# Maxima taken bank by bank, a norm's copy split over two engines, GpSimd's centring started later, and the experts' key products kept together

**Profiler page.** How to read it: one execution, slowest core, us unless ns; L and a number is a source line. 1 busy time by engine, 2 the same in 40 slices (tenths; PEclk the granted TensorE clock), 3 DMA queues, 4 the chain that set the end, 5 groups by cost and what they waited for, 6 DMA issues and landing times.

```text
span 246.7 us, 4597 instructions; the slowest of 8 cores (244.5 to 246.7 us)
## 1 busy us (share of the span) xinstructions
PE 236.7 (96%) x1833; PEld 193.3 (78%) x1833; DVE 136.4 (55%) x286; ACT 120.7 (49%) x285; POOL 52.7 (21%) x66
## 2 busy tenths in 40 slices
PE   7999999999999999999999999989999998999995
PEld 7878889888888788887887888765789887784852
DVE  0569363927146577677841677453457474358432
ACT  2168355446244666766672544963441532457210
POOL 1000610000000000019100325039909602253000
DMA  5995500000000400089389998264029969999800
GB/s 156 270 320 87 203 0 4 1 0 0 3 0 0 168 2 3 3 271 288 124 217 292 270 294 217 81 142 158 0 42 248 323 177 285 257 257 287 305 7 11
DMA packets 24037, 35.59 MB, mean 144 GB/s; under 512 B 4208, under 2 KB 10432, under 8 KB 24016
## 3 DMA queue, kind: packets, MB, share of 16 engines
q1 hardware_dynamic: 23584, 34.52, 47.9%
q10 hardware_dynamic: 432, 0.79, 1.1%
HBM read 35.24 MB, written 0.07 MB: 143 GB/s over the span
## 4 chain that ended last, share of the span: by engine, by line
PE 78%; DVE 12%; ACT 6%; issue 2%; POOL 0%; ACTq 0%; DVEq 0%; POOLq 0%
PE PS L1436 65%; PE PS L1461 9%; PE PS L2078 3%; DVE negmax L1027 2%; ACT probs L688 1%; ACT c_p L852 1%; DVE negmax L1030 1%; DVE c_pt_lo L991 1%; DVE bn L964 1%; DVE c_max L1279 1%; DVE a_qm L1350 0%; ACT gsig L757 0%; ACT c_pt_hi L631 0%; ACT a_p L913 0%; ACT gsig L763 0%
## 5 line engine op out<-in xcount | busy, mean ns | idle before, releaser
L991 DVE TENSOR_TENSOR kst<-PS,kst 64x512 fp32r<-64x512 f32 x32 | 22.0, 688 | 23.3 <-ACT kst L631 22.7
L631 ACT ACTIVATE kst<-PS 64x512 fp32r<-64x512 f32 x32 | 18.9, 592 | 13.2 <-PE PS L1436 12.7
L688 ACT ACTIVATE probs<-PS,negmax 128x512 f32<-128x512 f32 x32 | 21.6, 686 | 6.2 <-DVE negmax L1030 6.2
L1027 DVE TENSOR_REDUCE negmax<-PS 128x1 f32<-128x1024 f32 x16 | 19.2, 1219 | 2.0 <-PE PS L1436 2.0
L573 POOL CAST gwv_hi<-gwv 128x512 fp32r<-128x512 f32 x4 | 2.4, 606 | 78.8 <-DMA gwv<-in_L_attn_Wv 78.8
L1436 PE MATMUL PS<-wkv_hi,ct_hi 128*128 128x512 f32 x48 | 19.1, 398 | 0.0
L1436 PE MATMUL PS<-wkv_lo,ct_hi 128*128 128x512 f32 x48 | 18.7, 390 | 0.0
L1436 PE MATMUL PS<-wkv_hi,ct_lo 128*128 128x512 f32 x48 | 18.7, 390 | 0.0
L1436 PE MATMUL PS<-ct_hi,wkv_hi 128*128 128x512 f32 x48 | 18.1, 396 | 0.3 <-DVE wkv_lo L991 0.3
L1436 PE MATMUL PS<-ct_lo,wkv_hi 128*128 128x512 f32 x48 | 18.0, 394 | 0.0
L1436 PE MATMUL PS<-ct_hi,wkv_lo 128*128 128x512 f32 x48 | 17.8, 390 | 0.0
(11 more groups left out here) (377 smaller groups left out, 517.1 us busy)
## 6 DMA issues: line engine op xcount, KB each, us to landing
e_val<-in_L_ffn_values SPq DMA_DIRECT2D x4, 1024.0 KB, 12.5
cx<-in_ctx SPq DMA_DIRECT2D x2, 1536.0 KB, 11.6
ctx_in<-in_ctx SPq DMA_DIRECT2D x3, 768.0 KB, 6.2
wq_x<-in_L_xattn_Wq SPq DMA_DIRECT2D x1, 1024.0 KB, 14.8
wo_x<-in_L_xattn_Wo SPq DMA_DIRECT2D x1, 1024.0 KB, 5.6
gwv<-in_L_attn_Wv SPq DMA_DIRECT2D x1, 1024.0 KB, 6.2
gwg<-in_L_attn_Wg SPq DMA_DIRECT2D x1, 1024.0 KB, 12.1
gwo<-in_L_attn_Wo SPq DMA_DIRECT2D x1, 1024.0 KB, 14.6
```

The costliest lines, as they stand in the source:

```text
L631: return act.activation(out_ap, in_ap, ACT.Copy, scale=scale)
L688: act.activation(probs[:, j, :], PS[:, j, :], ACT.Exp, bias=negmax[:, n:n + 1], accum_out=sums[:, n, j:j + 1]).then_inc(exp_done, 1)
L991: return dve.tensor_tensor(out_ap, full, high.bitcast(F32), ALU.subtract)
L1027: ins = dve.tensor_reduce(negmax2[:, n, i:i + 1], PS[:, 2 * i:2 * i + 2, :], AX.XY, ALU.max, negate=True)
```

**Timings so far.**

- median of 3 executions (lowest to highest): 248.71 us (247.93 to 248.86)
- the profiled execution's own time: 248.4 us
- its span on the slowest core: 246.7 us
- spans of the 8 cores: 244.5 to 246.7 us
- granted TensorE clock, mean of a core: 0.999 to 1.000
- busy of the span: PE, DVE, ACT, POOL: 96%, 55%, 49%, 21%
- chain that ended last: PE, DVE, ACT, issue: 78%, 12%, 6%, 2%
- loop's stretch 107 to 119 us: PE, DVE, POOL busy: 11.54, 9.11, 7.39 us
- XT's second half on ScalarE ends: 138.77 us

**Computes.**

```python
x = x + _L0_xattn_ref(_layernorm(x), ctx_768, ...)      # 8 heads of 64 over 2048 context rows
x = x + _L0_attn_ref(_layernorm(x), ...)                # gated linear attention
x = x + _L0_ffn_ref(_layernorm(x), ...)
x = x + _L1_xattn_ref(_layernorm(x), ctx_768, ctx_768, ...)
x = x + _L1_attn_ref(_layernorm(x), ...)                # 16 heads of 32, own scores
x = x + _L1_ffn_ref(_layernorm(x), ...)                 # 16 experts of 128

def _L0_xattn_ref(x, context, Wq, Wk, Wv, Wo, bo):
    ...
    sim = jnp.einsum('bihd,bjhd->bhij', q, k) * SCALE
    attn = jax.nn.softmax(sim, axis=-1)
    out = jnp.einsum('bhij,bjhd->bihd', attn, v).reshape(B, Nq, H * D)
    return out @ Wo + bo

def _L0_attn_ref(inputs, Wq, Wk, Wg1, Wg2, Wv, Wg, bg, Wo):
    ...
    kg = _split_heads(inputs @ Wg1 @ Wg2, DK)
    ...

def _L1_attn_ref(x, w_qkv, b_qkv, w_out, b_out):
    ...
    scores = dot * dot / (vals - 2.0 * dot + EPSILON) * SCORE_SCALE
    ...
    return out @ w_out + b_out

def _L1_ffn_ref(input_tensor, expert_sel, keys, values):
    ...
    sel = jax.nn.sigmoid(jnp.einsum('bsd,ed->bse', input_tensor, expert_sel))
    scores = jax.nn.relu(jnp.einsum('bsd,edh->bseh', input_tensor, keys))
    return jnp.einsum('bseh,ehv,bse->bsv', scores, values, sel)
```

**Modification.** Row maxima are taken from each of the four banks instead of from two pairs, and joined by a reduction of four numbers instead of an operation on two. The second half of `XT` is copied by VectorE, ahead of its two copies of the rows; TensorE's gate factor starts its first two steps once the first half is there, and three filler products (`stay_warm(3, 7)`) and a wait on `wk_done` ahead of it are gone. GpSimd waits for `a_qm2`'s addition instead of for `a_qm` before it centres `aw_o`. The last step of the second key product stands ahead of the first turning, and the second turning follows the first directly. Event numbers are moved to match.

```diff
-            pool.wait_ge(a_dve, AQM_DONE)
+            pool.wait_ge(a_dve, AQM2_EPS_DONE)
             for k in range(KD):
                 pool.wait_ge(out_summed, AWO_SUMMED + k)
                 centre(aw_o[:, k, :], awo_mean[:, k:k + 1]).then_inc(awo_centred, 1)
...
-            take_xt(1)
+            act.wait_ge(xt_ps, XT_COUNT[1])
+            copy(XT[:, 0:2, :], by_tile(XT_BANKS[1][0], 2)).then_inc(g_act, 1)
...
-            def maximum(n, i):
-                dve.wait_ge(s_ps, NCH * n + 2 * (i + 1))
-                ins = dve.tensor_reduce(negmax2[:, n, i:i + 1], PS[:, 2 * i:2 * i + 2, :], AX.XY, ALU.max, negate=True)
-                if i == 1:
-                    link(ins)
-                    dve.tensor_tensor(negmax[:, n:n + 1], negmax2[:, n, 0:1], negmax2[:, n, 1:2], ALU.min
-                                      ).then_inc(max_done, 1)
+            def maximum(n):
+                for j in range(NCH):
+                    dve.wait_ge(s_ps, NCH * n + j + 1)
+                    ins = dve.tensor_reduce(negmax4[:, n, j:j + 1], PS[:, j, :], AX.X, ALU.max, negate=True)
+                link(ins)
+                dve.tensor_reduce(negmax[:, n:n + 1], negmax4[:, n, :], AX.X, ALU.min).then_inc(max_done, 1)
...
             moments(1)
             normed(1)
+            dve.wait_ge(xt_ps, XT_COUNT[1] + 1)
+            dve.tensor_copy(XT[:, 2:4, :], by_tile(XT_BANKS[1][1], 2)).then_inc(xt_ready, 1)
             keep_rows(1, 0)
             keep_rows(1, 1)
-            dve.wait_ge(xt_ready, 3)
+            dve.wait_ge(xt_ready, 2)
+            dve.wait_ge(g_act, XT_LOW_DONE)
             link(dve.tensor_copy(xt_hi[:, :, :], XT[:, :, :]))
...
             turn_norm(1)
-            pe.wait_ge(wk_done, 1)
-            stay_warm(3, 7)
             pe.wait_ge(gw_in, 64)
             pe.wait_ge(grank_in, 32)
-            pe.wait_ge(xt_ready, 3)
...
-            full_mm(PS[0:GATE_RANK, 6, 0:P], lambda k: wg1[:, k, :], lambda k: XT[:, k, :], KD).then_inc(g_ps, 1)
+            pe.wait_ge(g_act, XT_LOW_DONE)
+            for k in range(KD):
+                if k == 2:
+                    pe.wait_ge(xt_ready, 2)
+                ins = mm(PS[0:GATE_RANK, 6, 0:P], wg1[:, k, :], XT[:, k, :], k == 0, k == KD - 1)
+            ins.then_inc(g_ps, 1)
...
             expert_hidden(0, 5, range(KD)).then_inc(e_ps, 1)
-            expert_hidden(1, 2, range(KD - 1))
+            expert_hidden(1, 2, range(KD)).then_inc(e_ps, 1)
             turn_hidden(0, 6)
-            expert_hidden(1, 2, range(KD - 1, KD)).then_inc(e_ps, 1)
+            turn_hidden(1, 1)
             pe.wait_ge(eval_in, 16 * GROUPS)
             pe.wait_ge(x_done, 10)
             pe.wait_ge(e_act, EHT0_DONE)
             expert_values(0, 7, range(2))
-            turn_hidden(1, 1)
             expert_values(1, 4, range(2))
```

More of the change, by code:

```diff
@@ L132, in perceiver_program @@
         negmax = keep("negmax", [P, XH])
-        negmax2 = keep("negmax2", [P, XH, 2])
+        negmax4 = keep("negmax4", [P, XH, NCH])
         sums = keep("sums", [P, XH, NCH])
@@ L373, in perceiver_program @@
         g_act = sem("g_act")
-        G1_DONE, GLN_DONE = 1, 2
+        XT_LOW_DONE, G1_DONE, GLN_DONE = 1, 2, 3
         gv_done = sem("gv_done")
@@ L425, in perceiver_program @@
         e_ps = sem("e_ps")
-        ESELT_PS, EGATE_PS, ESQ_PS, EH0_PS, EHT0_PS, EH1_PS, EHT1_PS, EY0_PS, EY1_PS, EOUT0_PS, EOUT1_PS = range(1, 12)
+        ESELT_PS, EGATE_PS, ESQ_PS, EH0_PS, EH1_PS, EHT0_PS, EHT1_PS, EY0_PS, EY1_PS, EOUT0_PS, EOUT1_PS = range(1, 12)
         e_act = sem("e_act")
@@ L1093, in _ @@
                                       ).then_inc(own_ready, 1)
-            maximum(0, 0)
-            maximum(0, 1)
+            maximum(0)
             take_late_values(2)
@@ L1101, in _ @@
                 if n + 1 < XH:
-                    maximum(n + 1, 0)
-                    maximum(n + 1, 1)
+                    maximum(n + 1)
                 if n == 0:
@@ L1400, in _ @@
             dve.tensor_copy(a_op[:, HALVES[0]], PS[:, 5, 0:W]).then_inc(a_dve, 1)
-            dve.wait_ge(xt_ready, 8)
+            dve.wait_ge(xt_ready, 7)
             dve.tensor_tensor(e_xsq[:, :, :], e_xt[:, :, :], e_xt[:, :, :], ALU.mult).then_inc(e_dve, 1)
@@ L1881, in _ @@
             pe.wait_ge(wk_done, KD)
-            pe.wait_ge(xt_ready, 5)
+            pe.wait_ge(xt_ready, 4)
             def row_queries(m):
@@ L1997, in row_keys @@
                         ).then_inc(a_ps, 1)
-            pe.wait_ge(xt_ready, 7)
+            pe.wait_ge(xt_ready, 6)
             row_keys(0)
@@ L2071, in _ @@
             own_row_halves(fold, a_op, False)
-            pe.wait_ge(xt_ready, 8)
+            pe.wait_ge(xt_ready, 7)
             pe.wait_ge(e_act, ESELT_DONE)
```

**Effect.** Change in run time: +0.86%.

The changed kernel takes 1.0086 times the time of the kernel before, with a 95% interval of 1.006 to 1.0112: it is slower by 0.9%, about 2.1 us. The executions behind that ratio took 250.37, 250.56 and 250.79 us.

What follows compares the result with a forecast made beforehand. TensorE was taken to bound most of the span, with the change acting at its hand-over to VectorE. Terms 0.4 + 0.7 + 0.5 - 0.1 - 0.2 - 0.1 gave 1.2 us off, so 247.5 us, range 246.3 to 248.8.

Steps and rivals of the forecast that it cites:

- The loop: Attention heads' maxima: first head's TensorE idle gives 0.4 us, joining operation no longer waiting for GpSimd 0.7, shorter maxima cost 0.1.
- The norm: At the norm, two gate-factor steps run by the time three fillers took before, the rest after VectorE's copy: 0.5 us off.
- The experts' turns: After the fifth stage, experts' turns wait for the second gated scores: 0.1 us lost.
- The fifth stage as durations: a_qm2's addition without GpSimd's centring gives back 0.5 us; one score operation waits up to 1.04; stage 0.2 us slower net.
- The fifth stage as a place where TensorE stops: Fifth stage, priced only at 0.2 us net lost; no TensorE pause or clock fall was forecast there.
- The way to slower: Three score operations each wait 1.04 us for the centring, joining reduction still waits: about 250.2 us; over 0.5% slower, chance 0.08.

**Why the prediction was wrong.**

The measured cause, outright: GpSimd's later centring of the output weights leaves TensorE idle for 0.84 us in the fifth stage, between the last products on the rows and the turning (transposing) of the probabilities. After that pause one to three of the eight cores drop from full to half clock for about 10 us, lose about 4.3 us each, and set the time. On cores that keep their clock the change is worth about what was forecast, 1.2 us: 1.5 on core 0 of the two profiles, 0.9 between the medians of all such cores (244.5 and 245.4 us). With the centring put back alone the kernel took 247.04 us, 0.9954 of the time before; with three filler products in the pause and the centring left late it took 246.65 us, 0.9937; as it is it took 250.28 us in a second series, 1.0082.

- **The loop: 0.4 us for the first head, 0.7 for the operation that joins the maxima, less 0.1. The way of it was right; the size differs by core.** On core 0, at full clock in both profiles, the stretch from the first to the second norm shrank by 1.32 us, where 1.0 was forecast. The first head's pause of 0.44 us is gone. The operation that joins the maxima took 0.16 us at 116.42 although GpSimd had begun one of 1.27 us at 116.28, where the old one with two SBUF inputs took 1.25 us under such an operation. The page "SBUF — State Buffer" of the Trainium skill, section "Who interferes with whom", states that a tensor_reduce never contends with GpSimd on this chip while two SBUF inputs do against its reads; the trace agrees on both. On core 1, where the old joining operation took at most 0.55 us in its own profile, the stretch shrank by 0.58 us only: what this part gives depends on where GpSimd's operation happens to lie on a core. No run took the two parts of this gain apart.
- **The norm: 0.5 us for the three filler products taken out and the gate factor begun on the first half. Right.** The stretch to the next norm went from 24.51 to 24.00 us. The second half's copy took VectorE 0.42 us.
- **The experts' turns: 0.1 us lost. Slightly high.** The stretch from the first turning of the probabilities to the end took 16.23 us before and 16.24 us after at full clock.
- **The fifth stage as durations: 0.5 us back from a_qm2's addition, one score operation delayed, 0.2 net lost. Nearly right.** The addition went from 1.20 to 0.69 us, the first a_p product from 0.42 to 1.15, and the first turning came 0.3 us later in its stage, where 0.2 was forecast.
- **The fifth stage as a place where TensorE stops: the step that failed.** The prediction put the stage "at +0.2 net" and did not ask what TensorE does in between. The earlier addition brought TensorE 0.5 us sooner to a turning whose input came 0.3 us later. Only the 0.3 shows in the time of the turning; both add up in the pause. The trace of before showed how near it was: the products on the rows of 226.72 ran until the turning at 227.42, with no room between. The net of +0.2 priced the delay, and the clock stood in the sum at nothing; the pause with its fall cost 3.2 us (250.28 us against 247.04 with the centring put back).
- **The way to slower was not this one either.** It named three waits of 1.04 us for the centring and a joining operation that still waits, 250.2 us (three full waits in place of the one in the sum, with the joining operation's 0.7 not gained, add up to about 250.6). One operation waited markedly, for 0.73 us, and the joining operation did not. A time near 250 us came about by the clock.

That the pause, and not the centring itself, is what the fall goes with is shown by two kernels on one chip: with the centring early and a pause of 1.36 us made by another wait, 27 of 32 cores fell and the kernel took 252.24 us; with the centring late and the pause cut to 0.42 us by one filler product, none of 32 fell and it took 246.56 us. Against a plain rule by length stands a third: with the centring early and a pause of 0.97 us in one piece, longer than the 0.84 of the changed kernel but with no short ones behind it, none of 80 cores fell, on the chip on which 15 of 80 fell with the changed kernel.

Open is why some cores fall and others with the same pause do not, and why the late centring alone, in the kernel before, made 5 of 96 cores fall but the whole change 15 of 80, when both leave TensorE idle for 1.05 to 1.06 us around the turning. The two ran on different chips, which may be the reason; no run took them side by side. Whether the 0.97 us kept its clock for the 0.09 us less of idle or for its other arrangement is not shown either. The page "TensorE: Matmul & The Clock Gate" of the Trainium skill, section "Part 1: The HAM clock gate", describes a monitor of recent activity that runs free of the kernel's start. That would fit a fall that depends on the moment, but no run here shows it.

**What to carry to other kernels.**

When a move makes an engine arrive earlier at a hand-over and its input come later, add the two for the pause; in the time of the hand-over only the later input shows (here 0.5 and 0.3 us, and a pause of 0.84). On TensorE look at every new pause of the order of a microsecond, read the granted clock of each core behind it, and try filler products in it early: here 0.94 us of useless products were worth 3.6 us. With eight cores, a loss that hit one core in five (15 of 80) hit every one of 10 executions, and the timeline of an undisturbed core doesn't show it.

**What the runs showed of the hardware that was not expected.**

- Idle of 1.06 us around one point, 0.84 of it in one piece, with TensorE fully busy for the 3 us ahead (222 to 225), was followed by a clock of 0.50 from about 228 to 238 us, although TensorE was busy again in all that time.
- The fall is a matter of single cores: 15 of 80 in the changed kernel, 27 of 32 with a pause of 1.36 us. Each fallen core has nearly one of two mean clocks: 0.979, which is about 10 us at half clock, or 0.973, which was about 13 us on core 2 of the kernel with the 1.36 us pause (from before 228 to after 240 us). In the changed kernel all were at 0.979 and ended about 4 us after the median of the others.
- A copy from SBUF to SBUF waited for GpSimd where the reduction beside it did not: `rinv_wide` took 0.77 us at 116.87, and 0.23 in the kernel before at a time when GpSimd was idle; the reduction at 116.42 took 0.16 under the same GpSimd operation.
